# Absolute sums on ScalarE, four load buffers, last ternary halves behind the mixing, staggered residual loads, last bias at eviction, spread copies

### What is the reference?

```python
h = layernorm(x); hp = shift(h)                  # shift: the token before
xr, xk, xv = (mu * h + (1 - mu) * hp for mu in (mu_r, mu_k, mu_v))
r = sigmoid(xr @ Wr.T); ek = exp(u + xk @ Wk.T); v = xv @ Wv.T
x1 = x + (r * ek * v / (ek + 1e-8)) @ Wout.T
h2 = layernorm(x1); h2p = shift(h2)              # mixed again: xr2, xk2
x2 = x1 + sigmoid(xr2 @ cWr.T) * (square(relu(xk2 @ cWk.T)) @ cWv.T)
x3 = layernorm(x + x2)
scale = mean(abs(weight))                        # the weight of the last product
w_t = clip(round(weight / (scale + 1e-10)), -1, 1)
out = layernorm(x3 + (x3 @ (w_t * scale).T + bias))
```

### What does the change do?

- The absolute sums of the 32 halves move from VectorE (a reduction) to ScalarE (Abs with an accumulated sum), one behind each eviction of r or k.
- The loads of halves go through four buffers instead of two; the second pair lies where `sqt` lies.
- 24 ternary halves instead of 20 are made during r, k, v, two at a time in three places. The last 8 lie behind the whole mixing of ck; before, 6 of 12 lay within it. Their loads use the second pair of buffers and may start once the statistics of the second norm are done.
- Block 1 of the residual for o is loaded from unit 8 of block 0 on, block 2 from unit 8 of block 1 on; before, all three went out together.
- The residual for cv is loaded from ScalarE's queue, in four portions; `xp` has five buffers instead of eight, and its first five loads go out before the last ternary halves.
- The last bias is added when ScalarE evicts f8 (scale and bias, into `aT`), and VectorE adds that to the residual. Before, ScalarE added the bias to the normalized slab after its copy, and VectorE evicted.
- The copies to bf16 of block 0 are spread among the evictions of the last cr slabs, those of block 1 among the first f8 evictions; before, each stood as one piece of 16.
- In the last norm the multiplication of a group stands ahead of the addition of the group before it.

```diff
-FF1 = 20
+FF1 = 24
-ON_ACT = ("r", "k", "ck", "cr")
+ON_ACT = ("r", "k", "ck", "cr", "f8")
...
-    xp = at("xp", [128, 8, XP], F32, XIN)
+    xp = at("xp", [128, 5, XP], F32, XIN)
...
+    ffst2 = at("ffst2", [128, 2, 1024], F32, o_); o_ += 5504
...
+    def tern_buffer(t):
+        return t % 4 if t < FF1 else 2 + t % 2
...
         for h in range(32):
-            if h >= 2:
-                e.wait_ge(s_abs, h - 1)
-            e.dma_start(out=ff_dst(h), in_=half(h)).then_inc(s_ff[h % 2], 16)
+            if h >= 4:
+                e.wait_ge(s_abs, h - 3)
+            e.dma_start(out=ff_dst(h % 4), in_=half(h)).then_inc(s_ff[h % 4], 16)
...
         for t in range(FF1):
             tern_store(t)
-            tern_load(t + 2)
+            if t + 4 < FF1:
+                tern_load(t + 4)
         for b in range(3):
-            e.wait_ge(s_mm, U[("kvv"[b], 15, 2)] + 1)
+            e.wait_ge(s_mm, U[("o", 8, b - 1) if b else ("k", 15, 2)] + 1)
             for g in range(4):
                 e.dma_start(out=X[:, b, 4 * g + 1:4 * g + 5, :],
                             in_=xB[b, :, 4 * g:4 * g + 4, :]).then_inc(s_xo[b][g], 16)
+        for i in range(5):
+            x1_load(e, i)
+        e.wait_ge(s_st, 6)
+        tern_load(FF1)
+        tern_load(FF1 + 1)
         for t in range(FF1, 32):
             tern_store(t)
             if t + 2 < 32:
                 tern_load(t + 2)
-        for g in range(4):
-            e.wait_ge(s_mm, U[("ck", max(k for k in range(SL) if SLOT[LOAD[("ck", k)]] <= 7)
-                               if g < 2 else 15, 2)] + 1)
-            for b in range(3):
-                e.dma_start(out=x4(b, 4 * g, 4), in_=xB[b, :, 4 * g:4 * g + 4, :]).then_inc(s_x4[b][g], 16)
-            if g == 1:
-                for i in range(8):
-                    x1_load(e, i)
-        for i in range(8, 48):
+        for i in range(5, 48):
             x1_load(e, i)
...
+            elif w == "f8":
+                i = 16 * b + s
+                if i >= 4:
+                    e.wait_ge(s_x5, i - 3)
+                e.activation(aT[:, i % 4, lo:W], bank(key)[:, lo:W], AF.Identity,
+                             bias=vec[:, V_FB, s:s + 1], scale=scale_t[:, 0:1]).then_inc(s_ea, 1)
...
+        def x4_load(b, g):
+            e.dma_start(out=x4(b, 4 * g, 4), in_=xB[b, :, 4 * g:4 * g + 4, :]).then_inc(s_x4[b][g], 16)
+
+        def absum(h):
+            j = h % 4
+            e.wait_ge(s_ff[j], 16 * (h // 4 + 1))
+            e.activation(ff(j), ff(j), AF.Abs, accum_out=absacc[:, h:h + 1]).then_inc(s_abs, 1)
...
             e.activation(Xh[:, b, k, lo:W], x4c(b, k)[:, 1 + lo:343], AF.Copy).then_inc(s_x3b, 1)
-            e.wait_ge(s_x3b, 16 * b + k + 1)
-            e.activation(x4c(b, k)[:, 1 + lo:343], x4c(b, k)[:, 1 + lo:343], AF.Identity,
-                         bias=vec[:, V_FB, k:k + 1]).then_inc(s_x3f, 1)
...
                         evict(w, s, b)
+                        if h < 32:
+                            absum(h)
+                            h += 1
...
                 for key in mix_step(b, s):
                     scaled2(*key)
+                if b == 2 and s in (11, 12):
+                    for bb in range(3):
+                        x4_load(bb, s - 11)
+
+        for bb in range(3):
+            x4_load(bb, 2)
...
                 evict("cr", s, b)
+                if s == 2:
+                    x4_load(b, 3)
...
+                if b == 2:
+                    for k in range(4 * (s - SL + TAIL), 4 * (s - SL + TAIL + 1)):
+                        x3(0, k)
             square3(b, SL - 1)
-            if b >= 1:
-                for k in range(16):
-                    x3(b - 1, k)
+        for k in range(4 * TAIL, 16):
+            x3(0, k)
...
             for s in range(SL):
+                evict("f8", s, b)
                 if s % 2:
                     square5(b, s)
...
-                if b == 0 and s >= 8:
-                    x3(2, 2 * (s - 8))
-                    x3(2, 2 * (s - 8) + 1)
+                if b == 0:
+                    for k in (2 * s % 16, 2 * s % 16 + 1):
+                        x3(1 if s < 8 else 2, k)
...
-                if s < 8:
-                    for h in range(6 * (s - 2) + 2 * b, min(6 * (s - 2) + 2 * b + 2, 32)):
-                        absum(h)
-                if s >= 9 and t < FF1:
-                    tern(t)
-                    t += 1
+                if s >= 9:
+                    for _ in range(2 if b == 0 and s < 12 else 1):
+                        tern(t)
+                        t += 1
...
-                if b == 1 and s == 11:
-                    for t in range(FF1, FF1 + 6):
-                        tern(t)
...
-        for t in range(FF1 + 6, 32):
+        for t in range(FF1, 32):
             tern(t)
...
-        def evict_f8(s, b):
-            key = ("f8", s, b)
+        def add_f8(s, b):
+            i = 16 * b + s
             lo = lo_of("f8", b)
-            e.wait_ge(s_mm, U[key] + 1)
-            e.wait_ge(s_x3f, 16 * b + s + 1)
-            e.scalar_tensor_tensor(x4c(b, s)[:, 1 + lo:343], bank(key)[:, lo:W], scale_t[:, 0:1],
-                                   x4c(b, s)[:, 1 + lo:343], ALU.mult, ALU.add).then_inc(s_ed, 1)
+            e.wait_ge(s_ea, EV[("f8", s, b)])
+            e.tensor_add(x4c(b, s)[:, 1 + lo:343], x4c(b, s)[:, 1 + lo:343],
+                         aT[:, i % 4, lo:W]).then_inc(s_x5, 1)
...
-        for g in range(4):
-            z3(11, 2, g)
+        e.wait_ge(s_sq, SQI[(11, 7)] + 1)
+        lo = lo_of("f8", 2)
+        for g in range(5):
+            if g < 4:
+                scale_rows(11, x4(2, 4 * g, 4)[:, :, 1 + lo:343], 4)
+            if g > 0:
+                shift_rows(11, z_count(10) + g - 1, x4(2, 4 * g - 4, 4)[:, :, 1 + lo:343], 4)
```

More of the change, by code:

```diff
@@ L175, in build_program @@
     tmp = at("tmp", [128, 2, 344], F32, o_); o_ += 2752
-    sqt = at("sqt", [128, 2, 2, 344], F32, o_); o_ += 5504
+    sqt = at("sqt", [128, 2, 2, 344], F32, o_)
+    ffst2 = at("ffst2", [128, 2, 1024], F32, o_); o_ += 5504
     S_at = [(o_, o_ + 2752), (aT_at, aT_at + 2752)]
@@ L210, in build_program @@
     s_xa = [sem(f"s_xa{i}") for i in range(4)]
-    s_xp = [sem(f"s_xp{i}") for i in range(8)]
+    s_xp = [sem(f"s_xp{i}") for i in range(5)]
     s_w = [sem(f"s_w{i}") for i in range(16)]
@@ L219, in build_program @@
     s_v1 = sem("s_v1")
-    s_ff = [sem("s_ff0"), sem("s_ff1")]
+    s_ff = [sem(f"s_ff{i}") for i in range(4)]
     s_abs, s_thm, s_th, s_scr = sem("s_abs"), sem("s_thm"), sem("s_th"), sem("s_scr")
@@ L232, in build_program @@
     s_t1, s_pre = sem("s_t1"), sem("s_pre")
-    s_x3b, s_x3f = sem("s_x3b"), sem("s_x3f")
+    s_x3b, s_x5, s_abt = sem("s_x3b"), sem("s_x5"), sem("s_abt")
     s_out = [sem(f"s_out{g}") for g in range(4)]
@@ L247, in build_program, with ff, tern_landed @@
     MIXI = {key: i for i, key in enumerate(MIX)}
+    def ff(i):
+        return (ffst if i < 2 else ffst2)[:, i % 2, :]
+    def tern_buffer(t):
+        return t % 4 if t < FF1 else 2 + t % 2
+    def tern_landed(t):
+        if t < FF1:
+            return 16 * (8 + t // 4 + 1)
+        return 16 * (8 + FF1 // 4 + (t - FF1) // 2 + 1)
     def bank(key):
@@ L285, in x1_load @@
         _, s, b = CVS[i]
-        if i >= 8:
-            e.wait_ge(s_pre, i - 7)
+        if i >= 5:
+            e.wait_ge(s_pre, i - 4)
         e.wait_ge(s_x1s[b][s // 4], 16)
-        e.dma_start(out=xp[:, i % 8, :], in_=x1s[b, :, s, :]).then_inc(s_xp[i % 8], 16)
+        e.dma_start(out=xp[:, i % 5, :], in_=x1s[b, :, s, :]).then_inc(s_xp[i % 5], 16)
     def sync_prog(e):
@@ L324, in ff_dst @@
         def ff_dst(i):
-            return ffst[:, i % 2, :].rearrange("p (a q) -> p a q", q=128)
+            return ff(i).rearrange("p (a q) -> p a q", q=128)
         e.wait_ge(s_l1, 144)
         for h in range(32):
-            if h >= 2:
-                e.wait_ge(s_abs, h - 1)
-            e.dma_start(out=ff_dst(h), in_=half(h)).then_inc(s_ff[h % 2], 16)
+            if h >= 4:
+                e.wait_ge(s_abs, h - 3)
+            e.dma_start(out=ff_dst(h % 4), in_=half(h)).then_inc(s_ff[h % 4], 16)
         e.wait_ge(s_abs, 32)
         def tern_load(t):
-            if t >= 2:
-                e.wait_ge(s_tern, t - 1)
-            e.dma_start(out=ff_dst(t), in_=half(t)).then_inc(s_ff[t % 2], 16)
+            if t < FF1:
+                if t >= 4:
+                    e.wait_ge(s_tern, t - 3)
+            else:
+                e.wait_ge(s_tern, max(FF1, t - 1))
+            j = tern_buffer(t)
+            e.dma_start(out=ff_dst(j), in_=half(t)).then_inc(s_ff[j], 16)
         def tern_store(t):
@@ L343, in tern_store @@
                         ).then_inc(s_wts[t % 2], 16)
-        tern_load(0)
-        tern_load(1)
+        for t in range(4):
+            tern_load(t)
         for t in range(FF1):
             tern_store(t)
-            tern_load(t + 2)
+            if t + 4 < FF1:
+                tern_load(t + 4)
         for b in range(3):
```

(55 more changed lines are left out.)

### What did one profiled run look like?

The page is one execution under the profiler, slowest core; times in us unless marked ns, Lnnn a source line. Parts: engine busy times, 40 slices in busy tenths (PEclk is TensorE's granted clock), DMA queues, the critical chain, the costliest instruction groups (busy, mean ns, idle before and its releaser), DMA issues.

```text
span 1192.8 us, 19190 instructions; the slowest of 8 cores (1177.0 to 1192.8 us)
## 1 busy us (share of the span) xinstructions
PE 1000.7 (84%) x6374; PEld 653.3 (55%) x6374; DVE 652.5 (55%) x967; ACT 392.9 (33%) x719; POOL 104.3 (9%) x209
## 2 busy tenths in 40 slices
PE   7587659899899999779999983949999996588991
PEld 4354426566566666446666651626666664355660
DVE  0779863344324353245987665413444466557987
ACT  2678751101111111012355853401111115476110
POOL 1540001000000001000140000000000000000000
PEclk9698969999899999989999996979999998889995
DMA  9752139899857878997496026798666621100212
GB/s 223 180 164 64 55 87 195 190 194 188 176 96 153 188 152 185 186 245 253 107 195 128 2 40 164 154 275 227 119 115 111 118 64 54 56 16 1 96 72 118
DMA packets 52079, 161.18 MB, mean 135 GB/s; under 512 B 5776, under 2 KB 16144, under 8 KB 51984
## 3 DMA queue, kind: packets, MB, share of 16 engines
q0 software_dynamic: 17280, 62.92, 31.8%
q1 hardware_dynamic: 32976, 88.59, 25.5%
q10 hardware_dynamic: 1728, 8.45, 1.8%
HBM read 197.56 MB, written 21.10 MB: 183 GB/s over the span
## 4 chain that ended last, share of the span: by engine, by line
PE 42%; DMA 19%; DVE 17%; issue 11%; ACT 9%; DVEq 1%; SPq 1%; ACTq 0%; POOL 0%; POOLq 0%
PE ps L538 39%; DMA ffst<-wt_ffn 12%; DMA wsl<-wt_o 4%; DVE M L793 3%; ACT aT L650 2%; ACT aT L602 2%; DMA xp<-x1s 2%; ACT Xh L657 2%; DVE X L775 2%; DVE Xh L893 2%; DMA xa<-xB 1%; DVE absacc L811 1%; PE ps L481 1%; DVE x4a L775 1%; DVE w_t L823 1%
## 5 line engine op out<-in xcount | busy, mean ns | idle before, releaser
L538 PE MATMUL ps<-M,wsl 128*128 128x342 bf16 (+1 forms) x2304 | 344.0, 312 | 34.4 <-DVE M L793 22.5
L538 PEld LDWEIGHTS ps<-M,wsl 128*128 128x128 bf16 x2304 | 227.1, 99 | 151.1 <-issue 40.2
L538 PE MATMUL ps<-mb,wsl 128*128 128x342 bf16 (+2 forms) x1536 | 230.3, 312 | 44.5 <-ACT Xh L626 27.3
L538 PE MATMUL ps<-Xh,wsl 128*128 128x342 bf16 (+1 forms) x1536 | 226.6, 310 | 16.0 <-DVE x4a L918 16.0
L538 PEld LDWEIGHTS ps<-mb,wsl 128*128 128x128 bf16 x1536 | 150.6, 98 | 124.1 <-issue 47.1
L538 PEld LDWEIGHTS ps<-Xh,wsl 128*128 128x128 bf16 x1536 | 150.7, 98 | 92.2 <-issue 17.1
L618 ACT ACTIVATE r_t<-ps 128x342 f32<-128x342 f32 (+2 forms) x96 | 43.7, 456 | 358.2 <-PE ps L538 275.4
L538 PE MATMUL ps<-Xh,w 128*128 128x342 bf16 (+1 forms) x768 | 115.3, 312 | 11.0 <-DVE x4b L918 4.1
L538 PEld LDWEIGHTS ps<-Xh,w 128*128 128x128 fp8e4 x768 | 75.9, 99 | 51.1 <-issue 14.4
L602 ACT ACTIVATE aT<-xa,vec,c1mug 128x342 f32<-128x342 f32 (+1 forms) x144 | 85.0, 662 | 29.3 <-DVE M L793 19.2
L913 DVE TENSOR_TENSOR tmp<-ps,r_t 128x342 f32<-128x342 f32 (+1 forms) x48 | 24.5, 511 | 111.5 <-PE ps L538 98.9
(11 more groups left out here) (92 smaller groups left out, 759.0 us busy)
## 6 DMA issues: line engine op xcount, KB each, us to landing
ffst<-wt_ffn SPq DMA_DIRECT2D x64, 512.0 KB, 7.3
sx<-xB SPq DMA_DIRECT2D x24, 344.0 KB, 7.4
xa<-xB SPq DMA_DIRECT2D x24, 344.0 KB, 3.2
X<-xB SPq DMA_DIRECT2D x12, 688.0 KB, 43.9
x1s<-X ACTq DMA_DIRECT2D x12, 688.0 KB, 9.9
xp<-x1s SPq DMA_DIRECT2D x48, 172.0 KB, 4.6
wsl<-wt_r POOLq DMA_DIRECT2D x16, 512.0 KB, 9.3
wsl<-wt_k POOLq DMA_DIRECT2D x16, 512.0 KB, 8.6
```

The costliest lines, as they stand in the source:

```text
L538: mm = e.matmul(bank(key)[:, lo:W], lhs[:, k, :], rhs, start=(k == 0), stop=(k == CH - 1))
```

### How fast was the old version?

| | |
|---|---|
| time, median of 3 runs | 1196.44 us (1190.69 to 1199.34) |
| the profiled execution's own time | 1194.41 us |
| its span, slowest core | 1192.8 us |
| TensorE matmul busy | 1000.7 us (84%) |
| VectorE busy | 652.5 us (55%) |
| ScalarE busy | 392.9 us (33%) |
| moved by DMA | 161.18 MB |
| granted TensorE clock, mean of the slowest core | 0.925 |
| chain that ended last | PE 42%, DMA 19%, DVE 17%, issue 11%, ACT 9% |

### What did the forecast say?

TensorE, busy for most of the span, was taken to set the pace, so only its waits could be won. The terms sum to 54 us, some discounted for new load collisions, giving 1145 us, range 1118 to 1172.

### Did it help?

Change in run time: -3.8%.

The kernel after takes 1149.56 us (median of 4 runs, 1149.24 to 1151.10), the kernel before beside it 1195.92 us (median of 4). The ratio is 0.9617, with a 95% interval of 0.9590 to 0.9645: 46.4 us less. The profiled execution of after has a span of 1149.5 us on its slowest core; the granted clock there is 0.932, before it was 0.925.

What follows compares the result with a forecast made beforehand.

Steps and rivals of the forecast that it cites:

- five places where TensorE stood still: Waits in ck (20.2 us), start of cv (16.0), o (15.5), v's evictions (11.8), and statistics between cv and f8 (about 20).
- ck and the start of cv: Mixing free of ternary halves, residual loads on another queue and x1 early: 28 of 36 us of TensorE waits back.
- The absolute sums: In v, sums hold up evictions for 11.8 us; four buffers and another engine give perhaps 4 us.
- these loads are limited by DMA: In v, the absolute sums' loads are bound by DMA, so four buffers and another engine give only perhaps 4 us.
- o, 10 us forecast: In o, 15.5 us go to a residual late because three blocks share the DMA; staggering returns about 10 us.
- Between cv and f8: Sixteen copies with 0.58 us bias additions hold ScalarE and block 2's r gate; spreading copies, dropping additions gives about 10 us.
- in f8, 2 us: In f8, eviction by ScalarE gives 2 us or so.
- the two waits that this step counted: Between cv and f8, the two longest waits for the statistics come to about 20 us.
- The last norm: At the end, the pipelined last norm gives nothing.
- The way to the other side: Not faster, near 1200 us, if r, k, v's DMA overloads and residuals stall TensorE; within 1% 0.06, slower 0.03.
- Its second half: Residual for o, queued behind the ternary halves, and the late residual for cv stall TensorE as long as before.

### Why was the prediction right in its sum and wrong in its parts?

The main cause of the 46 us is not one thing. Three changes carry it: four more ternary halves made during r, k, v (undone alone: 1167.5 us, against 1149.6), four buffers instead of two for the loads of the absolute sums (undone alone: 1164.3 us), and the bias additions that ScalarE no longer makes one by one. With the copies in whole pieces the kernel took 1150.9 us, and with these additions put back on top 1175.5 us.

The prediction named 1145 us, from a sum of 54 us less a small discount; measured were 1149.6 us and 46.4 us. It chose the right five places where TensorE stood still. Of its terms only some hold. Times of stretches are means of eight cores.

- **ck and the start of cv, 28 us forecast, 15.9 measured.** The step said that freeing the mixing from the ternary halves, the residual on another queue and x1 fetched early would bring it. Each was put back, the two loads together: with six halves in the mixing the stretch took 338.7 us, with residual and x1 behind the halves 340.1, in the kernel after 340.2. Put back one at a time they only move the wait. What shortened it was the number of halves left there: with 12 instead of 8 it took 355.4 us, and before 356.1. The prediction did not price that number. It also took the eight halves still ahead of cv as a small rest; they took 65 us, from 706.4 us, when VectorE began the first, to 771.0, when it began the first sum of cv. Beside the residual on ScalarE's queue their loads took a median of 16.9 us to land. With three quarters of it loaded later they landed in 8.6 us, and the kernel took 1140.3 us.
- **The absolute sums, 4 us forecast, 9.3 measured** as a mean of eight cores (15.8 from the slowest core before to the slowest after). The step that failed is "these loads are limited by DMA". They were limited by two loads in flight. Put back to two buffers, still on ScalarE, r, k, v took 313.7 us, against 301.8 with four and 311.1 before. With two buffers the move to ScalarE gains nothing; four buffers on VectorE were not run.
- **o, 10 us forecast, 2.6 measured.** The step was that the residual lands late because all three blocks share the DMA, and that sent in three portions it lands in time. It did land faster: the median from issue to landing fell from 43.9 to 17.5 us. But its first portion stands in SyncE's queue behind the stores of the 24 ternary halves. It was issued 11.0 us behind o's first product, before 6.9 us, and TensorE still waited 11.3 us for it. With 20 halves early and the staggering kept it was issued 6.7 us ahead of that product and this wait was gone; but then o's weights took 33.7 us to land instead of 23.5, TensorE waited 13.7 us for them, and o took 143.4 us, before 142.7. So the sum left out the place in the queue and the weights that load at the same time. The staggering alone was not run.
- **Between cv and f8, 10 us forecast, and in f8, 2 us; 6.7 and 8.4 measured.** The first step was that sixteen copies with bias additions hold ScalarE, and with it the start of block 2. For the additions that is right: from the statistics of block 1 to those of block 2 it took 38.4 us before, 28.0 without the additions and with the copies in whole pieces, and 38.7 with the additions put back on top. The spreading of the copies, credited together with the additions, is worth nothing: with it the same took 31.6 us. Of the two waits that this step counted, the one ahead of the statistics of block 1 was never touched: it is 9.30 us before and after. The second step was that the eviction on ScalarE gains in f8. From there to the last statistics f8 took 124.5 us before, 116.1 after, 118.0 with the copies in whole pieces, and 135.0 with the additions put back on top. So the eviction is no gain by itself: with the additions kept it made f8 longer than before, and TensorE then waited 4.83 us for the first eviction behind a piece of copies and additions; the rest of the loss was not taken apart. All in all the additions put back cost 27.8 us, as much as ScalarE's time for 48 additions of 0.58 us; that each of them costs its own length is not shown, nor what they cost with the eviction on VectorE.
- **The last norm, nothing forecast:** from the last statistics to the end 21.4 us before and 21.0 after. Right.
- **The way to the other side,** 24 halves overloading r, k, v, did not come: 301.8 us with 24 and 301.7 with 20. Its second half came in part. The residual for o, queued behind the halves, still held TensorE for 11.3 us (before 15.5), and the stall at the start of cv grew from 16.0 to 27.0 us; the gain in ck before it outweighed that.

So the sum came right by luck: terms that were too high (ck and cv, o) and too low (sums, f8) made up for one another.

### What carries over to other kernels?

Before a wait is credited to where a piece of work stands, ask how much of it is left there: here the same work cost the same on either side of the mixing, and was saved only by doing it in a stretch that had room. A load that feeds the critical path and a bulk transfer that is needed later are to be sent apart in time; another queue doesn't keep them apart. Issuing a bulk load earlier can also make something else late, as with the weights of o, so look at what else loads then. A loop of load, use, load through two buffers can be slow by its round trip with the DMA looking busy, so try more buffers before calling it limited by bandwidth.

### What did the runs show that was not expected?

The busy share of the DMA engines said little about what was left in them. In the view of the DMA over part of the sums (195 to 300 us before, 190 to 290 us after), the digits are tenths of busy share in forty slices:

```profile
DMA  9999998999999974799969998999899985799799
...
DMA packets 5677, 20.77 MB, mean 198 GB/s; under 512 B 628, under 2 KB 628, under 8 KB 5669
```

```profile
DMA  9999999999999999999999999999999999999999
...
DMA packets 6352, 23.22 MB, mean 232 GB/s; under 512 B 701, under 2 KB 701, under 8 KB 6345
```

Before they are at nine tenths in most slices already, and still 17% more went through with four loads in flight (232 over 198 GB/s).

An absolute sum of 128x1024 numbers took 1.06 us on ScalarE and 0.19 us more for reading the accumulator, an instruction of its own in the trace; VectorE's reduction had taken 1.22 us. The move to ScalarE saved no engine time.
